# Rows of q and k spread through a scratch in memory, and the weights split by two other engines, in an attention and expert kernel

**Trace summary.** How to read it: one execution, slowest core, us unless ns; L and a number is a source line. 1 busy time by engine, 2 the same in 40 slices (tenths; PEclk the granted TensorE clock), 3 DMA queues, 4 the chain that set the end, 5 groups by cost and what they waited for, 6 DMA issues and landing times.

```text
span 443.8 us, 11739 instructions
## 1 busy us (share of the span) xinstructions
PE 333.8 (75%) x3844; PEld 251.4 (57%) x3845; DVE 329.4 (74%) x638; ACT 280.2 (63%) x523; POOL 293.9 (66%) x293
## 2 busy tenths in 40 slices
PE   5777656866767745777998799949999999999500
PEld 2333324545545524455665577648989898999400
DVE  7896557999999996899486966626767676667357
ACT  3987743444867862436885678917767666766355
POOL 8499866668878787027767788623777777777700
PEclk9999956999998985669998999989999999999855
DMA  8930000000000000001111141022232322222087
GB/s 274 415 66 11 1 3 12 12 11 11 13 11 9 1 0 1 0 13 51 49 38 48 54 142 59 31 69 59 84 92 81 94 69 83 83 85 64 15 304 264
DMA packets 34251, 30.89 MB, mean 70 GB/s; under 512 B 13461, under 2 KB 30488, under 8 KB 33825
## 3 DMA queue, kind: packets, MB, share of 16 engines
q1 hardware_dynamic: 29664, 21.89, 16.6%
q0 software_dynamic: 4544, 8.44, 5.8%
HBM read 17.55 MB, written 12.62 MB: 68 GB/s over the span
## 4 chain that ended last, share of the span: by engine, by line
PE 36%; DVE 29%; issue 15%; POOL 9%; ACT 6%; DMA 3%; POOLq 1%; SPq 1%; DVEq 0%; ACTq 0%
POOL results L479 4%; DVE Z L858 4%; DVE Mx L853 4%; PE banks L1463 3%; PE banks L1462 3%; DVE E L922 3%; PE banks L1448 2%; PE banks L1464 2%; PE banks L1450 2%; PE banks L1449 2%; PE banks L1250 2%; PE banks L1379 2%; POOL E L400 2%; PE banks L1383 2%; PE banks L1381 2%
## 5 line engine op out<-in xcount | busy, mean ns | idle before, releaser
L479 POOL DMA_INDIRECT results<-E,qRep x78 | 86.2, 1106 | 43.7 <-issue 27.7
L469 POOL DMA_INDIRECT gathered<-xs,slot x64 | 68.9, 1076 | 45.3 <-DVE xs L1003 21.8
L400 POOL TENSOR_TENSOR E<-E,rZ 128x1024 f32<-128x1024 f32 x32 | 67.4, 2128 | 23.3 <-DVE rZ L861 23.3
L1138 DVE TENSOR_TENSOR E<-kRep,E 128x512 f16<-128x512 f32 x78 | 54.0, 692 | 37.4 <-ACT E L716 37.1
L714 ACT ACTIVATE kRep<-banks 128x512 f32<-128x512 f32 x78 | 47.0, 602 | 44.8 <-PE banks L1450 25.6
L604 ACT ACTIVATE E<-banks 128x1024 f32<-128x1024 f32 x32 | 33.3, 1099 | 39.6 <-PE banks L1259 39.6
L1462 PE MATMUL banks<-wprojL,E 128*128 x312 | 56.3, 220 | 2.2 <-DVE E L1138 1.4
L922 DVE TENSOR_TENSOR E<-kRep,E 128x512 f16<-128x512 f32 x64 | 46.0, 734 | 15.3 <-ACT E L677 14.8
L676 ACT ACTIVATE kRep<-banks 128x512 f32<-128x512 f32 x64 | 38.7, 604 | 29.3 <-PE banks L1365 28.6
L1379 PE MATMUL banks<-wprojL,E 128*128 128x128 f16 x256 | 48.1, 225 | 11.9 <-DVE E L922 11.7
L1464 PE MATMUL banks<-wprojH,E 128*128 x312 | 55.8, 219 | 0.0
(11 more groups left out here) (202 smaller groups left out, 908.6 us busy)
## 6 DMA issues: line engine op xcount, KB each, us to landing
qRep<-gathered SPq DMA_DIRECT2D x39, 129.0 KB
qRep<-results SPq DMA_DIRECT2D x8, 512.0 KB, 6.9
E<-in_wfc_t SPq DMA_DIRECT2D x1, 2560.0 KB, 13.6
X<-in_x SPq DMA_DIRECT2D x4, 512.0 KB, 6.6
kPad<-kRep SPq DMA_DIRECT2D x128, 8.0 KB
out<-X SPq DMA_DIRECT2D x8, 256.0 KB, 4.3
xs<-in_wproj_t SPq DMA_DIRECT2D x1, 1280.0 KB, 14.5
results<-E,qRep POOLq DMA_INDIRECT x78
```

What stands on the lines that cost most here:

```text
L400: g.tensor_tensor(heads, heads, rZ[:, k % 2, :].unsqueeze(1).unsqueeze(3).broadcast_to([P, HH // 2, P, 2]), ALU.mult).then_inc(attn_ready, 1)
L469: g.indirect_dma_start(out=gathered, out_offset=bass.IndirectOffsetOnAxis(ap=slot[:, k, i:i + 1], axis=0), in_=xs[:, i, :], in_offset=None ...
L479: g.indirect_dma_start(out=results, out_offset=bass.IndirectOffsetOnAxis(ap=xg[:, k, h, 2 * D:ROW].bitcast(I32), axis=0), in_=yg[:, k, h, ...
L1138: v.tensor_tensor(gL[:, j, 2 * c:2 * c + 2], hid[:, 2 * j + c].rearrange("p (c q) -> p c q", c=2), gH[:, j, 2 * c:2 * c + 2], ALU.subtract ...
```

**Old kernel.**

| what | value |
|---|---|
| median of 3 runs | 446.2 us (445.46 to 447.79) |
| the profiled execution | 445.53 us, span 443.8 us |
| PE busy | 333.8 us, 75% of the span |
| DVE busy | 329.4 us, 74% |
| ACT busy | 280.2 us, 63% |
| POOL busy | 293.9 us, 66% |
| chain that ended last | PE 36%, DVE 29%, issue 15%, POOL 9%, ACT 6% |
| HBM read, written | 17.55 MB, 12.62 MB |

**Reference program.**

```python
def attention(qi, ki, vi, Wq, Wk, Wv, Wo):     # qi (16, 256, 128); ki, vi (16, 64, 128); 16 heads of 8
    q, k, v = (heads(x @ W.T) for x, W in ((qi, Wq), (ki, Wk), (vi, Wv)))   # (16, 16, rows, 8)
    scores = einsum('bhqd,bhkd->bhqk', q, k) / sqrt(8)
    attn = softmax(scores, axis=1)             # over the heads
    return merge(einsum('bhqk,bhkd->bhqd', attn, v)) @ Wo.T

def experts(x):                                # 8 routed experts, 2 of them per token, and 2 shared ones
    raw = x @ centroids.T
    top = top_k(sigmoid(raw + routing_bias), 2)
    w = softmax(sigmoid(raw) at top)
    f = lambda x, Wfc, Wproj: gelu(x @ Wfc.T) @ Wproj.T
    return x + sum(f(x, shared n)) + sum(w * f(x, expert at top))

x = x + attention(layernorm(x), ctx, ctx, Wq, Wk, Wv, Wo)
x = x + experts(layernorm(x))
```

**Patch.** q and k projections take their weight columns in another order (two copies on VectorE), so that a group of rows needed together lies side by side. The split halves of k, and of q a step at a time, are stored by DMA into scratch tensors in memory (`k_rows`, `q_rows`) and loaded from there into `kPad` and `qRep`; the selection matrices, their matmuls, the copies of their results and `kRep` are gone. The second pair's `kPad` is loaded in four parts, one behind each q step, and `wo` is loaded after them. GpSimd no longer scales or splits the experts' weights: ScalarE scales and makes the high halves, VectorE the low ones, part of both within the first two units. `hid` gets its own storage. VectorE normalises the first pair of every step, where ScalarE did for all steps but the first.

```diff
+        hid = sb("hid", [P, FC, BANK])
+        q_rows = nc.dram_tensor("q_rows", (PAIRS, 2, P, 2 * S), F16, kind="Internal").ap()
+        k_rows = nc.dram_tensor("k_rows", (2, P, 2, PAIRS * SK), F16, kind="Internal").ap()
...
+        wqP, wkP = (xs_flat[:, 2 * D * i:2 * D * i + 2 * D].bitcast(F32) for i in range(2))
...
+            def pad_k(pair, quarters=(0, 1, 2, 3)):
+
+                j = pair % 2
+                if pair > 1:
+                    sp.wait_ge(raw_ready, 2 * pair - 2)
+                for quarter in quarters:
+                    b, odd = divmod(quarter, 2)
+                    for low in range(2):
+                        src = k_rows[low].rearrange("(b o d g) h (a s) -> b o d (g h) a s", b=2, o=2, d=DK, s=SK)
+                        for i in range(2):
+                            r = 64 * low + 32 * i + 16 * b + DK * odd
+                            sp.dma_start(kPad[r:r + DK, j, odd, :, b], src[b, odd, :, :, pair]
+                                         ).then_inc(kPad_loaded[j], 16)
+
+            def spread_q(n):
+
+                for j in range(2):
+                    sp.wait_ge(qlo_ready, 2 * n + j + 1)
+                    sp.dma_start(q_rows[2 * n + j].rearrange("l p n -> p l n"), qs[:, j]).then_inc(q_stored[j], 16)
+                for j in range(2):
+                    pair = 2 * n + j
+                    sp.wait_ge(q_stored[j], 16 * n + 16)
+                    src = q_rows[pair].rearrange("l (r g) n -> (l r) (g n)", g=QUARTER)
+                    for i in range(2):
+                        sp.dma_start(qRep[64 * i:64 * i + 64, pair].rearrange("p g q -> p (g q)"), src
+                                     ).then_inc(q_loaded[pair], 16)
+
+            sp.wait_ge(klo_ready, 2)
+            sp.dma_start(k_rows.rearrange("l p h n -> p l h n"), ks).then_inc(k_stored, 16)
+            sp.wait_ge(masks, BASICS + 2)
+            sp.wait_ge(k_stored, 16)
+            pad_k(0)
+            for n in range(PAIRS // 2):
+                spread_q(n)
+                pad_k(1, (n,))
...
                                      wo_t[64 * half + 2 * DK * j:64 * half + 2 * DK * (j + 1), :]).then_inc(wo_loaded, 16)
-            ov = out.rearrange("(a b p c) d -> p a b (c d)", a=PAIRS, p=P, c=2)
...
-            sp.wait_ge(masks, BASICS + 2)
-            for side in range(2):
-                sp.wait_ge(spread_out[side], 2)
-            for pair in range(PAIRS):
+            for pair in range(2, PAIRS):
...
-            pool.wait_ge(wfc_loaded, 16)
-            pool.sem_inc(own_waits, 1)
-            with pool.Fori(0, NE) as e:
-                g.tensor_tensor(wfc_f32[:, e], wfc_f32[:, e], consts[:, 2, 0:1].broadcast_to([P, F]),
-                                ALU.mult).then_inc(wfc_scaled, 1)
...
             def high_w(lo, hi):
+                act.wait_ge(wfc_loaded, 16)
                 for e in range(lo, hi):
-                    act.wait_ge(wfc_scaled, e + 1)
-                    s.activation(wfcH[:, e], wfc_f32[:, e], ACT.Copy).then_inc(wfcH_ready, 1)
-
-            def high_proj(part):
-                lo, hi = PROJ_PARTS[part]
+                    s.activation(wfcH[:, e], wfc_f32[:, e], ACT.Copy, scale=W_SCALE).then_inc(wfcH_ready, 1)
+
+            def high_proj(lo, hi):
+                act.wait_ge(wproj_loaded, 48)
                 for e in range(lo, hi):
-                    act.wait_ge(proj_scaled, e + 1)
-                    s.activation(wprojH[:, e], proj_f32[part][:, e - lo], ACT.Copy).then_inc(projH_ready, 1)
-
...
                     if again:
-                        act.wait_ge(spread[0], 2 * n + j + 1)
-                        act.wait_ge(spread[1], 2 * n + j + 1)
+                        act.wait_ge(q_stored[j], 16 * n)
                     s.activation(qs[:, j, 0], q_ps[j], ACT.Copy).then_inc(qhi_ready, 1)
 
             def spread_v(j, pair):
...
             copy_xnT(PAIRS // 2 - 1)
-            spread_q_out(PAIRS // 2 - 2)
+            high_proj(0, 3)
             high_q(PAIRS // 2 - 1, True)
-            spread_v(0, 0)
-            spread_v(1, 1)
-            high_proj(0)
-            spread_q_out(PAIRS // 2 - 1)
-            for part in (1, 2):
-                high_proj(part)
+            s.activation(tables[:, 1:2], eps[:], ACT.Exp)
+            act.wait_ge(masks, BUILT)
+            act.wait_ge(V_ready, 2)
 
             def copy_o(u, k):
                 act.wait_ge(o_ready, u + 1)
...
                 for k in range(4):
                     u = 4 * n + k
+                    if first:
+                        act.wait_ge(wfcL_ready, min(4 * k + 4, NE))
+                        if k == 2:
+                            act.wait_ge(k_stored, 16)
+                        if k == 3:
+                            for j in range(2):
+                                act.wait_ge(q_stored[j], 16 * (PAIRS // 2))
+                            act.wait_ge(projL_ready, 1)
                     exps(u, k, not first)
+                    if first and k < 2:
+                        high_proj(3 + 4 * k, min(7 + 4 * k, NE))
+                        spread_v(k, k)
...
+            def rows_first(out, w):
+
+                return v.tensor_copy(out.rearrange("p (h x g) -> p h x g", h=2, g=QUARTER),
+                                     w.rearrange("p (h g x) -> p h x g", h=2, g=QUARTER))
...
+            def low_w(lo, hi):
+
+                for e in range(lo, hi):
+                    dve.wait_ge(wfcH_ready, e + 1)
+                    v.scalar_tensor_tensor(wfcL[:, e], wfc_f32[:, e], W_SCALE, wfcH[:, e],
+                                           ALU.mult, ALU.subtract).then_inc(wfcL_ready, 1)
+
+            def low_proj(lo, hi):
+
+                for e in range(lo, hi):
+                    part = [hi <= e for _, hi in PROJ_PARTS].count(True)
+                    dve.wait_ge(projH_ready, e + 1)
+                    v.scalar_tensor_tensor(wprojL[:, e], proj_f32[part][:, e - PROJ_PARTS[part][0]], W_SCALE, wprojH[:, e],
+                                           ALU.mult, ALU.subtract).then_inc(projL_ready, 1)
 
...
+            dve.wait_ge(ctx_loaded, 48)
+            rows_first(wkP, wk).then_inc(wkP_ready, 1)
             first_stats(0)
+            for half in range(2):
+                dve.wait_ge(khi_ready, half + 1)
+                v.tensor_tensor(ks[:, 1, half], k_ps[half], ks[:, 0, half], ALU.subtract).then_inc(klo_ready, 1)
...
+            first_norm(2)
+            first_stats(3)
+            low_q(1)
+            low_w(2, 4)
+            inverse(3)
+            first_norm(3)
+            low_w(4, 6)
+            low_q(2)
+            low_w(6, NE)
+            low_q(3)
...
                     max_heads(u, k)
+                    if first and k < 2:
+                        low_proj(7 * k, min(7 * k + 7, NE))
...
-            def spread_q(n):
-                for j in range(2):
-                    pe.wait_ge(qlo_ready, 2 * n + j + 1)
-                    spread_parts(2 * n + j + 2, 1, qs[:, j, 0], qs[:, j, 1], True)
-
-            pe.wait_ge(V_ready, 2)
-            pe.wait_ge(select_ready, 2)
-            pe.wait_ge(klo_ready, 2)
-            spread_parts(0, 0, ks[:, 0, 0], ks[:, 1, 0], False)
             transposes(0, False)
-            spread_parts(1, 0, ks[:, 0, 1], ks[:, 1, 1], True)
             project_q(0, False)
             with pe.Fori(1, PAIRS // 2) as n:
                 transposes(n, True)
-                spread_q(n - 1)
                 project_q(n, True)
-            spread_q(PAIRS // 2 - 1)
             pe.wait_ge(masks, BUILT)
 
             def raw_scores(u, k, pair, first):
...
+                        at = 2 * (h // 2 % QUARTER) + h // HH
                         last = t.matmul(scores[:, i, P * (h % 4):P * (h % 4) + P],
-                                        kPad[:, k // 2, h % 2, h // 2].rearrange("p b s -> p (b s)"),
-                                        qRep[:, pair, h // 2, P * (k % 2):P * (k % 2) + P],
+                                        kPad[:, k // 2, h % 2, at].rearrange("p b s -> p (b s)"),
+                                        qRep[:, pair, at, P * (k % 2):P * (k % 2) + P],
...
-            pe.wait_ge(wo_loaded, 16 * 4 * NGRP)
-            for side in range(2):
-                pe.wait_ge(spread_out[side], PAIRS + 2)
+            pe.wait_ge(klo_ready, 2)
+            pe.wait_ge(V_ready, 2)
 
             def four_units(n, first=False, inputs=False):
                 for k in range(4):
                     u = 4 * n + k
                     if k % 2 == 0:
                         pe.wait_ge(kPad_loaded[k // 2], 16 * PAD_PARTS * (n + 1))
+                        pe.wait_ge(q_loaded[2 * n + k // 2], 32)
                     raw_scores(u, k, 2 * n + k // 2, first and k == 0)
+                    if first and k == 3:
+                        pe.wait_ge(wo_loaded, 16 * 4 * NGRP)
                     if not (first and k < 3):
                         project_out(u - 3, (k - 3) % 4, first and k == 3)
```

(131 more changed lines are left out.)

**After the run.** The edit cost 2.2% of the run time.

The kernel takes 456.4 us (median of 9 runs, 455.56 to 457.17) against 446.4 us before (10 runs beside it): ratio 1.0215, 95% interval 1.0192 to 1.0238. It is slower, by 10 us.

The account below looks back on a forecast made before the run. It took the in-order DMA queue to replace the VectorE, TensorE and ScalarE chain as bound: first maximum 4 us later, weight halves adding 1 to 3 us, unit 2 held 5 us later by the second k; 451 us, range 443 to 459.

Parts of the forecast that it names:

- the mechanism up to the first unit: Before the first maximum over heads: the in-order DMA queue replaces the spreading matmuls and copies; maximum near 58 us, 4 later.
- the queue up to the first unit: DMA queue: k stored about 26 us, first padded k filled by 36 us, then q steps of 8.5 to 9 us each.
- the third step's stores: The last q step's high half waits for them until about 57 us, standing before the first exponentials on ScalarE.
- weight halves between the first units "add 1 to 3 us": Split weight halves, about 0.63 us each, lie between the first units and add 1 to 3 us.
- I take what unit 2 gains or loses for the gain or loss of the kernel: Behind the maxima of the first units only the weight splits' place changes, so unit 2's 5 us delay is the kernel's.
- the 73 to 74 us forecast: Unit 2's maximum, held by the second padded k's last part landing near 72 us; 5 us later than before.
- The other side: k stored by 21 us, issue 0.45, landing 2.5 us: first unit near 45, time 440 us; faster by over 0.5%: 0.24.

**Why the prediction was wrong in size.**

The prediction said slower, 451 us within 443 to 459 us; measured were 456.4 us. The direction and the mechanism up to the first unit held; the loss was sized at 5 us and was 10.

**The main cause.** The stage ahead of the units' steady stride got longer: unit 4's maximum over heads starts at 91.0 us instead of 81.6, and from there to the end it is 361.5 us, before 362.2 us. Two series, each in its own order, end there within 0.7 us of each other. One is the DMA queue: the k store waits 13.9 us behind the experts' weights, then come 16 issues of 0.70 us for the first padded k, four q steps of 8 us, 16 issues for `wo`, and 16 for the third padded k, which is in at 89.6 us. The other is the weight halves on ScalarE and VectorE between the first units: they delay unit 3's exponentials, which end at 90.3 us. Unit 4's raw scores need both. The second begins at unit 0, which the queue releases 3.7 us later than before, so that the k store's place delays both. With both cleared (k store ahead of the weights, `wo` ahead of it, all halves before unit 0) the kernel took 446.9 us, the time of before, with q and k still passing through memory. With the halves alone moved it took 456.8 us, with the k store alone moved 449.7 us, with these two moved and `wo` left where it was 450.3 us. Clearing the queue with the halves left between the units was not run; with the k store alone moved, the exponentials ahead of unit 4 already ended 0.4 us later than the queue, so 449 to 450 us is an estimate for it.

**Right: the queue up to the first unit.** The prediction put the k store's landing at 26 us, the first padded k at 36 us, the third step's stores at about 57 us and the first maximum near 58 us. The trace has 25.9, 37.2, 55.9 and 58.2 us. A transfer's place in an issue order that waits inside was read well from issue times and landings of the kernel before. That the last number fits so closely is in part luck: an issue took 0.70 us instead of the 0.6 assumed, 1.2 us more over the first padded k, while the first two q steps took 15.4 us instead of 17.5. Of the Trainium skill, the page "DMA: Bandwidth & Descriptors", section "Queues, rings and completion order", says that each DMA engine consumes a queue's descriptors in ring order; the k store's 13.9 us, against 3.4 us once it stood ahead of the weights, agrees.

**Wrong in size: weight halves between the first units "add 1 to 3 us".** From unit 0's to unit 2's maximum it was 19.7 us, before 14.4: 5.3 us. With the 3.7 us by which unit 0 came later (4 were forecast), unit 2 came 9.0 us later and not 5. The price of one half, 0.63 us, was right, but the low halves on VectorE wait for ScalarE's high ones, which stand behind the exponentials, and the sum over heads and the next maximum then queue behind them. So these halves, which fill no wait, put a whole round between two engines into the chain. With the split alone changed on the kernel before, unit 0 to unit 2 was 6.4 us longer; that kernel took 457.7 us, 10.5 us more than before, most of the rest from halves that stood between copies of q there and fall into waits in the change.

**Wrong: "I take what unit 2 gains or loses for the gain or loss of the kernel".** The prediction followed the queue only to the second padded k. The queue goes on: `wo` had moved behind the q steps, and the third padded k behind `wo`. With no halves left between the units, unit 2's maximum came at 75.4 us, near the 73 to 74 us forecast, and yet unit 4 had to wait until 91.0 us for the last of the third padded k, and the time was 456.8 us. So even without the halves between the units the queue alone brings the whole loss. In the change itself unit 2 lost 9.0 us and unit 4 9.4, so that taking unit 2's loss for the kernel's would have come out; that is luck, since the two series happen to end together.

**The other side** (k stored by 21 us, an issue of 0.45 us, 440 us) did not come about. With the k store ahead of the weights the padded k could start at 16.1 us, but an issue for the padded k took 0.64 us at the least, the first maximum started at 52.2 us instead of the 45 us hoped for the first unit, and the kernel still took 449.7 us.

What the split took off GpSimd, 44 us of busy time, was not on the way of the units: GpSimd had finished its splits at 63 us in the kernel before, and its first normalisation waited until 67.8 us for VectorE's reciprocal.

**What to carry to other kernels.**

When copies on busy engines are replaced by transfers, follow the issuing engine's program to its end, not to the first wait that it releases: what is moved behind the new transfers (here `wo`, and by it the third padded k) can be the later limit. Where two series end at the same time the chain of waits names only one, and removing that one gains nothing; look at how far behind it the other is before naming a cause. Work shared out to engines that "have time" must be put into a stretch where they wait anyway, such as the 15.4 us for which ScalarE stood idle here, and not behind an instruction of the chain.

**What was not expected of the hardware.**

The 16 small loads of the first padded k took 11.2 us to issue with nothing else in flight, and 14.8 us where the k store had been put ahead of the weights and these were still in flight; two of the 16 then took 2.58 and 2.14 us, most others 0.65 us. With `wo` put ahead as well and all halves made early (446.9 us) two of them took 2.56 and 2.14 us. Issuing was thus slower with the weight loads in flight; what held those two issues the traces do not show.

An 8 KB transfer into the padded k cost 0.65 us of the issuing engine's time against 2.1 us from its issue to its landing, and 16 of them cost 11.2 us (16 of `wo`, 8 KB each too, cost 7.5 us). The Trainium skill, "DMA: Bandwidth & Descriptors", section "Issuing engines are not separate DMA queues", calls the time to initiate a DMA "usually small relative to the DMA itself"; for transfers as small as these the trace has a third of the transfer's time for one, and for 16 in a row five times the landing of the last, and the measurement decides.
